# Ten resident tables instead of eight in a DLRM tower, with ids loaded table by table and unrolled gathers

## The edit

Ten tables are resident: the nine of 1000 rows and one of 1250 (82 chunks a block instead of 64). 16 tables are gathered. The one-hot ring has 16 slots that run over all chunks. Ids are loaded one table at a time into five buffers; those of tables 5 to 9 are requested at the start of a SyncE round, those of tables 0 to 4 of the next block as buffers come free. Tables and weights come through five staging buffers that lie over `z`, `h1` and `h2`. The gathers are unrolled, read their indices from `ids_all` directly, and wait before each group of four. ScalarE takes over the copies of all products and the rounding of `z` and `dense`. The pairs' matmul has 27 columns of weights instead of 32, with the banks cleared once at the start.

```diff
-ROWS, CH = 125, 8
-NT = 8
+ROWS = 125
+NT = 10
+RESIDENT = sorted(range(26), key=lambda f: SIZES[f])[:NT]
+CHUNKS = [SIZES[f] // ROWS for f in RESIDENT]
+SLOTS = 16
+STAGES, UNIT = 5, 8 * D
+IDB = 5
...
-        L1_STEP = 6
+        L1_STEP = 7
...
         def turns0(j):
-            return range(TU)[2 * (j - T_STEP):2 * (j - T_STEP) + 2] if j >= T_STEP else []
+            return {3: [0], 5: [1], 7: [2], 9: [3]}.get(j, [])
+        def turns1(t, u):
+            return {(0, 1): [0, 1], (1, 0): [2, 3]}.get((t, u), [])
...
-            def next_inputs(b):
-                sp.wait_ge(onehot_ready, b * NT * CH)
-                for part in range(2):
-                    load_idb(b, part)
+            def early_idb(b):
+                for j in range(IDB):
+                    sp.wait_ge(onehot_ready, (b - 1) * KCH + FIRST[NT - IDB + j + 1])
+                    load_idb(b, j)
+            def late_idb(b):
+                for j in range(IDB, NT):
+                    sp.wait_ge(onehot_ready, b * KCH + FIRST[j - IDB + 1])
+                    load_idb(b, j)
...
             with sp.Fori(1, NB - 1) as b:
-                next_inputs(b + 1)
+                late_idb(b)
+                early_idb(b + 1)
+                next_dense(b + 1)
                 exchange(b)
                 store_y(b - 1)
+            late_idb(NB - 1)
             exchange(NB - 1)
...
-            def gather(t, indices):
+            def gather(b, t):
                 for k, f in enumerate(GATHERED):
+                    if k % 4 == 0 and b > 0:
+                        pool.wait_ge(rows_transposed, (b - 1) * TL * TU + t * TU + k // 4 + 1)
                     pool.indirect_dma_start(
                         out=rows[:, t, k, :], out_offset=None, in_=tables[f],
-                        in_offset=bass.IndirectOffsetOnAxis(ap=indices[:, k:k + 1], axis=0),
+                        in_offset=bass.IndirectOffsetOnAxis(ap=ids_all[:, b, t, k:k + 1], axis=0),
...
-            with pool.Fori(1, NB) as b:
+            for b in range(1, NB):
                 for t in range(TL):
-                    pool.wait_ge(idx_ready, (b - 1) * TL + t + 1)
-                    pool.sem_inc(tiles_begun, 1)
-                    gather(t, idx[:, t, :])
+                    gather(b, t)
...
+            def z_rest(b, k):
+                dve.wait_ge(z_hi_ready[k], b + 1)
+                nc.vector.tensor_tensor(z_lo[0:ZROWS, k, :], z[0:ZROWS, k, :], z_hi[0:ZROWS, k, :].bitcast(fp32),
+                                        ALU.subtract).then_inc(z_lo_ready[k], 1)
...
             def rest_of_block(b, ahead):
-                for j in range(2, STEPS):
-                    compare(b, j)
-                    if j == L1_STEP:
-                        split_z(b - 1)
...
+                for j in range(2, NT):
+                    compare_table(b, j)
+                    if j == L1_STEP + 1:
+                        for k in range(ZC):
+                            z_rest(b - 1, k)
                 if mlp_inside(b):
                     split_h1(b - 1, [0, 1])
-                    split_dense(b)
                     split_h1(b - 1, [2, 3])
-                for t in range(TL):
-                    copy_products(b, t, ahead)
+                    dense_rest(b)
+                for k in range(SLOTS) if ahead else []:
+                    compare(b + 1, k)
+                    if k == SLOTS // 2:
+                        layer3_terms(b - 1)
```

More of the change, by code:

```diff
@@ L12 @@
 C = B // NB
-ROWS, CH = 125, 8
-NT = 8
-RESIDENT = [f for f in range(26) if SIZES[f] == ROWS * CH][:NT]
+ROWS = 125
+NT = 10
+RESIDENT = sorted(range(26), key=lambda f: SIZES[f])[:NT]
+CHUNKS = [SIZES[f] // ROWS for f in RESIDENT]
+FIRST = [sum(CHUNKS[:j]) for j in range(NT + 1)]
+KCH = FIRST[NT]
+SLOTS = 16
 GATHERED = [f for f in range(26) if f not in RESIDENT]
@@ L18 @@
 ORDER = RESIDENT + GATHERED + [26]
-FP = 32
+STAGES, UNIT = 5, 8 * D
+TABLE_UNITS = [(j, c, min(8, CHUNKS[j] - c)) for j in range(NT) for c in range(0, CHUNKS[j], 8)]
+UNITS_UPTO = [sum(1 for u in TABLE_UNITS if u[0] <= j) for j in range(NT)]
+NU = len(TABLE_UNITS)
+W_UNITS = 3
+IDB = 5
 H1, H2 = 512, 256
@@ L60, in build @@
         ones = sb("ones", [P, 1])
-        rowid = sb("rowid", [P, CH])
+        rowid = {n: sb(f"rowid{n}", [P, n]) for n in sorted(set(CHUNKS))}
         ids_all = sb("ids_all", [P, NB, TL, NG], i32)
[L63 to L68, removed]
+        idb = sb("idb", [P, IDB, C], i32)
+        tab_hi = sb("tab_hi", [P, KCH, D], f32r)
+        tab_lo = sb("tab_lo", [P, KCH, D], f32r)
+        onehot = sb("onehot", [P, SLOTS, C], f32r)
         rows = sb("rows", [P, TL, NG, D])
         dense_x = sb("dense_x", [P, C])
-        et = sb("et", [P, TL, P // 2, FP, 2])
+        et = sb("et", [P, TL, P // 2, F, 2])
         zc = sb("zc", [P, F, TL * G])
+        shared = nc.sbuf_base
         z = sb("z", [P, ZC, C])
         z_hi, z_lo = (sb(n, [P, ZC, C], f32r) for n in ("z_hi", "z_lo"))
+        h1 = sb("h1", [P, 2, C])
+        h1_hi, h1_lo = (sb(n, [P, H1 // P, C], f32r) for n in ("h1_hi", "h1_lo"))
+        h2 = sb("h2", [P, H2 // P, C])
+        stage = nc.alloc_sbuf_tensor_at("stage", [P, STAGES, UNIT], fp32, offset=shared)
         dense_hi, dense_lo = (sb(n, [P, C], f32r) for n in ("dense_hi", "dense_lo"))
@@ L129, in build @@
         consts_ready = sem("consts_ready")
-        pad_ready = sem("pad_ready")
+        banks_cleared, ones_rounded = sem("banks_cleared"), sem("ones_rounded")
         ids0_loaded, ids_loaded = sem("ids0_loaded"), sem("ids_loaded")
-        idx_ready = sem("idx_ready")
-        idb_loaded = [sem(f"idb_loaded{i}") for i in range(2)]
+        idb_loaded = [sem(f"idb_loaded{i}") for i in range(IDB)]
         dense_loaded, dense_copied = sem("dense_loaded"), sem("dense_copied")
-        table_loaded = [sem(f"table_loaded{i}") for i in range(2)]
-        tiles_begun = sem("tiles_begun")
+        unit_loaded = [sem(f"unit_loaded{i}") for i in range(STAGES)]
         weights_loaded = sem("weights_loaded")
@@ L186, in mlp_inside, with onehot_free @@
             return not (early(b, 1) or last_block(b))
-        def onehot_slot(j, c):
-            return (j % 2) * CH + c
+        def onehot_free(b, k):
+            if k >= SLOTS:
+                return b * KCH + k - SLOTS + 1
+            return (b - 1) * KCH + range(k, KCH, SLOTS)[-1] + 1
         def turns0(j):
-            return range(TU)[2 * (j - T_STEP):2 * (j - T_STEP) + 2] if j >= T_STEP else []
[L195 to L205, removed]
+            return {3: [0], 5: [1], 7: [2], 9: [3]}.get(j, [])
+        def turns1(t, u):
+            return {(0, 1): [0, 1], (1, 0): [2, 3]}.get((t, u), [])
         def products_in(t, u):
@@ L220, in load_dense, with load_idb @@
                 sp.dma_start(dense_x[:, :], dense_t[:, bass.ds(b * C, C)]).then_inc(dense_loaded, 16)
[L222 to L232, removed]
+            def load_idb(b, j):
+                sp.dma_start(idb[:, j % IDB, :], col_ids[j, bass.ds(b * C, C)].partition_broadcast(P)).then_inc(idb_loaded[j % IDB], 16)
@@ L234, in load_table, with stage_free, load_unit @@
+            def stage_free(i):
+                if i >= STAGES:
+                    sp.wait_ge(hi_ready, i - STAGES + 1)
+                    sp.wait_ge(lo_ready, i - STAGES + 1)
+            def load_unit(i):
+                j, c, n = TABLE_UNITS[i]
+                stage_free(i)
+                src = tables[RESIDENT[j]].rearrange("(p c) d -> p (c d)", c=CHUNKS[j])
                 for rows_ in (slice(0, 112), slice(112, ROWS)):
-                    sp.dma_start(stage[rows_, j % 2, :], src[rows_]).then_inc(table_loaded[j % 2], 16)
+                    sp.dma_start(stage[rows_, i % STAGES, 0:n * D],
+                                 src[rows_, c * D:(c + n) * D]).then_inc(unit_loaded[i % STAGES], 16)
@@ L237, in _ @@
             sp.dma_start(ids_all[:, 0, :, :], row_ids[:, 0]).then_inc(ids0_loaded, 16)
             load_idb(0, 0)
-            load_table(0)
-            load_table(1)
-            load_idb(0, 1)
+            load_unit(0)
+            for j in range(1, IDB):
+                load_idb(0, j)
+                load_unit(j)
             load_dense(0)
-            for j in range(2, NT):
-                load_table(j)
             sp.dma_start(ids_all[:, 1:NB, :, :], row_ids[:, 1:NB]).then_inc(ids_loaded, 16)
[L247 to L253, removed]
+            for i in range(IDB, NU):
+                load_unit(i)
+                if i < NT:
+                    sp.wait_ge(onehot_ready, FIRST[i - IDB + 1])
+                    load_idb(0, i)
@@ new lines, in _ @@
+            for i in (NU, NU + 1):
+                stage_free(i)
+                for k in (2 * (i - NU), 2 * (i - NU) + 1):
+                    n = ZROWS if k < ZC else D
+                    sp.dma_start(stage[0:n, i % STAGES, (k % 2) * H1:(k % 2 + 1) * H1],
+                                 w1[k * ZROWS:k * ZROWS + n]).then_inc(unit_loaded[i % STAGES], 16)
+            i = NU + 2
```

(202 more changed lines are left out.)

57 lines of the change are left out of this document (15 added, 42 removed).

## The program it belongs to

```python
e = jnp.stack([tbl_f[ids[:, f]] for f in range(26)], axis=1)      # written out in the original
combined = jnp.concatenate([e, r_dense_x[:, None, :]], axis=1)
z = jnp.einsum('bfd,bgd->bfg', combined, combined)[:, TRIU_I, TRIU_J]
h = jnp.concatenate([z, r_dense_x], axis=1)
h = jnp.maximum(h @ W_top1 + b_top1, 0.0)
h = jnp.maximum(h @ W_top2 + b_top2, 0.0)
y = h @ W_top3
```

## Baseline

| what | us |
|---|---|
| time, median of 3 runs | 403.79 (403.25 to 404.14) |
| the profiled execution's own time | 403.47 |
| its span | 401.6 |
| PE busy | 311.8 (78%) |
| POOL busy | 278.5 (69%) |
| DVE busy | 232.9 (58%) |
| ACT busy | 107.9 (27%) |
| granted TensorE clock, mean | 0.885 of full |
| last product copy of VectorE (L721) in blocks 0 to 7, starts at | 75.13, 122.80, 163.69, 205.32, 247.26, 296.01, 344.32, 378.44 |
| DVE idle before the compares (L630), ended by an id load | 58.6 |

### Its profile

One profiled execution on the slowest core, in us unless ns is written; L12 is line 12 of the kernel. 1 busy time (PEld: TensorE's weight loads), 2 busy tenths in 40 slices (PEclk: granted clock), 3 DMA queues, 4 the chain that ended last, 5 costly groups with the idle time before them and its releaser, 6 DMA issues.

```text
span 401.6 us, 14825 instructions
## 1 busy us (share of the span) xinstructions
PE 311.8 (78%) x6004; PEld 293.0 (73%) x6004; DVE 232.9 (58%) x686; ACT 107.9 (27%) x238; POOL 278.5 (69%) x295
## 2 busy tenths in 40 slices
PE   0478803899569995999699968992889918997797
PEld 0478703799558994999499957991789918986696
DVE  4279633594447954695469546954369533791142
ACT  2035320132310342133213221322213212132123
POOL 6777777777777777777777777777777777775000
PEclk9859975799959998899879997998699968999799
DMA  7987598353835335435434592539234492431330
GB/s 158 143 210 208 162 70 196 85 136 69 123 89 121 96 79 140 105 106 80 142 89 126 76 143 71 146 71 122 78 86 132 70 132 71 109 109 45 53 63 0
DMA packets 51558, 43.29 MB, mean 108 GB/s; under 512 B 32775, under 2 KB 45447, under 8 KB 51534
## 3 DMA queue, kind: packets, MB, share of 16 engines
q1 hardware_dynamic: 42318, 24.05, 34.0%
q0 software_dynamic: 9216, 18.89, 17.2%
HBM read 36.94 MB, written 5.98 MB: 107 GB/s over the span
## 4 chain that ended last, share of the span: by engine, by line
PE 35%; DMA 22%; issue 15%; POOL 13%; DVE 11%; SPq 2%; ACT 1%; DVEq 0%; POOLq 0%
POOL rows L316 13%; DMA idb<-in_col_ids 11%; PE gram L399 9%; PE ring_m L356 7%; DVE onehot L630 7%; PE ring_m L357 6%; DMA stage<-in_tbl 4%; DMA rows<-in_tbl,idx 4%; PE ring_t L367 3%; DVE tab_lo L735 2%; DMA scratch<-zc 1%; PE gram L406 1%; PE ring_m L405 1%; PE gram L407 1%; PE gram L405 1%
## 5 line engine op out<-in xcount | busy, mean ns | idle before, releaser
L316 POOL DMA_INDIRECT rows<-in_tbl,idx x252 | 241.7, 959 | 77.1 <-issue 76.4
L630 DVE TENSOR_SCALAR onehot<-idb,rowid 125x256 fp32r<-125x256 int32 x512 | 159.6, 384 | 59.7 <-DMA idb<-in_col_ids 58.6
L356 PE MATMUL ring_m<-onehot,tab_hi 125*128 125x256 f32 x512 | 136.1, 302 | 23.2 <-DVE onehot L630 10.7
L357 PE MATMUL ring_m<-onehot,tab_lo 125*128 125x256 f32 x512 | 131.6, 292 | 0.0
L356 PEld LDWEIGHTS ring_m<-onehot,tab_hi 125*128 125x128 f32 x512 | 102.7, 201 | 26.6 <-issue 23.3
L357 PEld LDWEIGHTS ring_m<-onehot,tab_lo 125*128 125x128 f32 x512 | 103.2, 202 | 0.0
L399 PE MATMUL gram<-et 128*32 128x27 f32 x4096 | 60.2, 209 | 32.7 <-issue 29.5
L399 PEld LDWEIGHTS gram<-et 128*32 128x32 f32 x4096 | 52.4, 126 | 43.1 <-issue 38.8
L519 ACT COPY et<-ring_t 128x512 f32<-128x512 f32 (+1 forms) x80 | 43.2, 586 | 71.3 <-PE ring_t L367 68.1
L367 PE MATMUL ring_t<-ident,rows 128*128 128x128 f32 x288 | 43.7, 290 | 23.3 <-DMA rows<-in_tbl,idx 23.2
L367 PEld LDWEIGHTS ring_t<-ident,rows 128*128 128x128 f32 x288 | 34.0, 147 | 24.6 <-issue 23.9
(11 more groups left out here) (82 smaller groups left out, 281.4 us busy)
## 6 DMA issues: line engine op xcount, KB each, us to landing
idb<-in_col_ids SPq DMA_DIRECT2D x8, 896.0 KB, 15.4
scratch<-zc SPq DMA_DIRECT2D x28, 182.2 KB
rows<-in_tbl,idx POOLq DMA_INDIRECT x252
stage<-in_tbl SPq DMA_DIRECT2D x8, 448.0 KB
z<-scratch SPq DMA_DIRECT2D x16, 117.0 KB
idb<-in_col_ids SPq DMA_DIRECT2D x8, 128.0 KB, 3.9
dense_x<-in_r_dense_x SPq DMA_DIRECT2D x8, 128.0 KB, 11.2
z<-scratch SPq DMA_DIRECT2D x8, 104.0 KB
```

Of the source, the lines that this page charges most:

```text
L316: pool.indirect_dma_start(out=rows[:, t, k, :], out_offset=None, in_=tables[f], in_offset=bass.IndirectOffsetOnAxis(ap=indices[:, k:k + 1] ...
L356: nc.tensor.matmul(out, tab_hi[0:ROWS, j, c, :], chosen, start=(c == 0), stop=False)
L357: nc.tensor.matmul(out, tab_lo[0:ROWS, j, c, :], chosen, start=False, stop=(c == CH - 1)).then_inc(onehot_used, 1)
L630: nc.vector.tensor_scalar(onehot[0:ROWS, onehot_slot(j, c), :], idb[0:ROWS, j, :], rowid[0:ROWS, c:c + 1], None, ALU.is_equal).then_inc(on ...
```

## Timing with the edit

The kernel now needs 19.1% more time.

The changed kernel takes 482.95 us (median of 4 runs, 477.03 to 484.14) beside 403.97 for the kernel before: ratio 1.191, 95% interval 1.179 to 1.203. It is slower by 79 us. The forecast was 422 us, in a range of 385 to 440: the direction was right, the size was not.

The account below looks back on a forecast made before the run. The prediction took SyncE's order, with late ids behind the exchange, to bound the middle blocks: 60 + 6 x 49.5 + 40 + 23 + 2 outside the span gives 422 us, range 385 to 440 in 8 cases of 10.

Parts of the forecast that it names:

- Gathers no longer pace the run: GpSimd's gathers paced the kernel before; with 32 gathers, 40 us a block, that floor falls by 40 us.
- Late ids: Ids of tables 5 to 9, requested behind SyncE's exchange, arrive some 16 us into a block; TensorE needs them after 11.
- a middle block lasts about 50 us: Blocks between first and last: ids, VectorE compares, picks and layers in sequence take about 50 us instead of 41.6.
- the matmuls of the added chunks: On TensorE, 18 more chunks a block at 0.24 us each add 4.3 us a block.
- Block 0: First block, which waited for rows until 75 us, should end near 60, table loads no longer behind the id load.
- Block 7: The last block, entered in the sum at 40 us.
- The tail: The unchanged part after the last block, entered in the sum at 23 us.
- The other side: SyncE free early enough keeps TensorE busy: 41 to 42 us a block, about 372 us; chance of faster 0.28.

## Afterwards

### Why the prediction was right in direction and wrong in size

**What made the kernel slower.** Two waits, on two engines, and neither is work that the change added. First, TensorE's code: as the changed program lies in memory, the loop over blocks 1 to 6 is fetched again in every pass after the first. With only the loop's start moved to the beginning of a block of code as it is fetched (16 KB, one packet), and one branch more, the time fell from 482.95 to 442.6 us and the code packets from 64 to 19; the 45 that went are those of blocks 2 to 6. Second, the ids of tables 5 to 9, requested by SyncE behind the exchange of the block before: with the loop so placed, the ids of tables 5 and 6 asked for ahead of the exchange took the time to 419.97 us, and with those of tables 7 to 9 taken off SyncE as well it was 396.07. Taken in this order, 40.4 us belong to the code and 46.5 to the ids, 86.9 together, against a loss of 79. The split hangs on the order: with the code still fetched anew, the ids of tables 5 and 6 alone brought 19.6 us, and VectorE then waited for no ids in blocks 2 to 6. The 8 us over are what the rest of the change gains, a ratio of 0.982 to the kernel before. In that run block 0 ends 12 us sooner, the six middle blocks are together as long as before (45.0 us on average against 44.9), and block 7 is 4 us longer. Blocks 5 and 6, which took 48.5 us before, are 4.9 and 4.5 us shorter, and blocks 1 to 4 are 2 to 4 us longer: in the middle blocks the change gained nothing on balance.

**Gathers no longer pace the run: right.** The forecast had 32 gathers, 40 us a block, falling out of the way. They did: GpSimd's idle time before a gather is mostly a wait for TensorE (99.6 us).

**Late ids: right, and nearly to the size.** The forecast reasoned that the ids would come 16 us into a block while TensorE has used tables 0 to 4 after 11, and that a middle block would last about 50 us. With the code fetch out of the way the ids of table 5 came 16 us into the block, VectorE waited 8.00 us for them, TensorE 5.54, and the middle blocks took 51.4 us. The one miscount is small: tables 5 to 8 have 32 chunks and not 34, 0.6 us. Even so the kernel took 442.6 us with only the loop moved, and not 422: 12 us of that lie in the six middle blocks, 5 in block 7 and 3 in block 0.

**The failed step: "a middle block lasts about 50 us", as a sum without TensorE's code.** The middle blocks took 57.9 us, and 51.4 with only the loop moved: the missing term is 6.5 us a block. The sum had the matmuls of the added chunks (0.24 us each) but took it that code is there when the engine wants it. In block 4 the trace of the changed kernel has 4.55 us of idle time at the head of the pass, 2.00 and 1.72 us inside the products, and 24 picks at half pace after the head wait. That the code stayed loaded before the change could be read from its profile: 18 packets on the instruction queue, and passes that began 0.37 to 0.47 us after the products. A pass had 750 matmul and as many weight-load records; the change makes it 782 of each, and the code ahead of the loop grew too, so that the loop need not begin at the same place within a fetch block. Where it begins in either kernel is not on record.

The Trainium skill, "Runtime: NRT & Kernel Launch", section "Instruction fetch mechanics", says that code is fetched in blocks of 16 KiB (256 instructions), that TensorE has room for 2048 instructions, and that a taken branch to a block that is not held forces a fetch before the engine can go on. The packets agree with the block (0.29 MB / 18 = 16 KB), and the wait at the loop's head with the stall, 4.55 us here. The same section of the Trainium skill says, counting with 32 KiB, that only two blocks are held and that there is no gain from locality; here the runs differ for TensorE: with the loop moved, a body of more than 1,564 instructions was passed six times on 19 packets for the whole program, none of them between 117 and 376 us, so it stayed loaded. How many blocks stay, and by which rule the loop's place decides, these runs do not settle: with the loop of the kernel before moved to instruction 230 of a block (423.81 us, 36 packets), only two of the six passes paid, with nine packets each.

**Smaller terms.** Block 0 was put at 60 us and ended at 64.9, with waits of 0.76 and 2.03 us for code inside its products. Block 7 was put at 40 and took 45.5, since its ids were late too (TensorE waited 5.96 us for VectorE in it): with the ids of tables 5 and 6 asked for ahead of the exchange, and nothing else changed, it took 40.7 us, and with only the loop moved it stayed at 45.4. The tail was put at 23 and took 24.2.

**The other side.** If SyncE were free early, the forecast said, a block would cost 41 to 42 us and the kernel take 372. With no ids behind the exchange and the loop well placed the kernel took 396.07: it did beat the kernel before, as that branch had it, but the middle blocks were longer. Block 1 took 49.8 us and blocks 2 to 6 43.8 to 44.9, some 21 us above the branch's sum together; block 0 ended 3 us later than forecast. Why block 1 is longer than the rest was not looked into.

### What to carry to other kernels

Before a long loop is made longer, look at the page's instruction queue and at the idle time before the first instruction of a pass. Here idle time called "issue", at the same places in pass after pass and with more code packets, was code being fetched, and moving the loop's start tested that without touching the work. A request that stands behind a long wait in an engine's program comes late (here 13 us after the products ended): put requests with an early condition ahead of the wait, or on another engine. When two waits overlap, taking one away shows only its own part: while the code was fetched anew, the early ids of two tables brought 19.6 us and left VectorE no wait for ids in blocks 2 to 6; once it was not, the ids were worth 46.5 us.

### What the runs showed of the hardware that was not expected

The same instructions, one loop moved, changed the time by 40.4 us in one kernel (8%) and by 20 us the other way in another (5%). Straight code is not free either: in block 0 of the changed kernel, whose code lies ahead of the loop, TensorE waited 0.76 and 2.03 us inside the products, and in block 7, behind the loop, 0.8 to 1.9 us at a time, with five code packets in block 0 and six in block 7. The same products, passed in the well-placed loop with no packet fetched, have no such waits inside them. And the wait at the loop's head is paid twice: after the 4.55 us the picks ran 0.21 us apart for 5.7 us instead of 0.12, at a granted clock of 0.50. In windows of one block that clock was 0.85 with both waits, 0.93 with the loop placed well and 1.00 with the ids on time too.
